# mLSTM layers: the entries beyond the diagonal cleared by GpSimd in the decays, in place of a mask added to the logits on TensorE

## What was changed

The mask tile, its bf16 copy and the bf16 identity go, with one DMA and two ScalarE copies at each block's start, and so do the two mask matmuls of every head. After ScalarE's exponent, GpSimd sets the entries with t > s of both diagonal blocks (256 columns) of the head's decay tile to zero by one `affine_select` in place, and VectorE's product waits for that instead of for the exponent. GpSimd's program is laid out like ScalarE's: the first four heads, and then head n + 4 ahead of the steps of row n + 1.

```diff
@@ GpSimd
-            for row in schedule(POOL_STEPS, POOL_ENDS, nh):
-                for what, which in row:
+            def clear_future(n):
+
+                decay_ready.wait(pool, n, 1)
+                both = decay[:, n % (2 * QUAD)].rearrange("p (i s) -> p i s", s=P)[:, 0:3:2, :]
+                pool.affine_select(both, both, [[0, 2], [1, P]], ALU.is_ge, 0.0, base=0,
+                                   channel_multiplier=-1).then_inc(cleared.sem, 1)
+
+            table = schedule(POOL_STEPS, POOL_ENDS, nh)
+            for what, which in table[0]:
+                step(what, which)
+            for n in range(QUAD):
+                clear_future(n)
+            for n in heads:
+                if n + QUAD < B * nh:
+                    clear_future(n + QUAD)
+                for what, which in table[n + 1]:
                     step(what, which)
+            for what, which in table[-1]:
+                step(what, which)
@@ TensorE, logits(n)
-                pe.matmul(ps_m[:, S:W], a_parts[:, par, P:S], selb[:, r, 0:P], start=False, stop=False,
-                          skip_group_check=True)
-                for at in (0, S):
-                    last = pe.matmul(ps_m[:, at:at + P], identb[:], lowerb[:], start=False, stop=True,
-                                     skip_group_check=True)
-                last.then_inc(m_ready.sem, 1)
+                pe.matmul(ps_m[:, S:W], a_parts[:, par, P:S], selb[:, r, 0:P], start=False, stop=True,
+                          skip_group_check=True).then_inc(m_ready.sem, 1)
@@ ScalarE, start
-            act.wait_ge(weights_in, 48)
-            act.activation(identb[:], ident[:], ACT.Copy)
-            act.activation(lowerb[:], lower[:], ACT.Copy)
+            act.wait_ge(weights_in, 32)
@@ VectorE, combine(n)
-                decay_ready.wait(dve, n, 1)
+                cleared.wait(dve, n, 1)
```

More of the change, by code:

```diff
@@ L1108, in mlstm_phase @@
         selb = m.sb("selb", [3 * PART_ROWS, R, S], BF16)
-        identb = m.sb("identb", [P, P], BF16)
-        lower = m.sb("lower", [P, P])
-        lowerb = m.sb("lowerb", [P, P], BF16)
         ones = m.sb("ones", [R, S])
@@ L1208, in mlstm_phase @@
         decay_ready = Tally(m.sem("decay_ready"), 1)
+        cleared = Tally(m.sem("cleared"), 1)
         c_ready = Tally(m.sem("c_ready"), 1)
@@ L1271, in _ @@
             sp.dma_start(sel[:], w["sel"]).then_inc(weights_in, 16)
-            sp.dma_start(lower[:], w["lower"]).then_inc(weights_in, 16)
             sp.dma_start(ow[:], w["ow"].broadcast_to([P, D])).then_inc(weights_in, 16)
@@ L1453, in logits @@
                           skip_group_check=True)
-                pe.matmul(ps_m[:, 0:S], a_parts[:, par, 0:P], selb[:, r, :], start=False, stop=False,
+                pe.matmul(ps_m[:, 0:S], a_parts[:, par, 0:P], selb[:, r, :], start=False, stop=True,
                           skip_group_check=True)
-                pe.matmul(ps_m[:, S:W], a_parts[:, par, P:S], selb[:, r, 0:P], start=False, stop=False,
-                          skip_group_check=True)
-                for at in (0, S):
-                    last = pe.matmul(ps_m[:, at:at + P], identb[:], lowerb[:], start=False, stop=True,
-                                     skip_group_check=True)
-                last.then_inc(m_ready.sem, 1)
+                pe.matmul(ps_m[:, S:W], a_parts[:, par, P:S], selb[:, r, 0:P], start=False, stop=True,
+                          skip_group_check=True).then_inc(m_ready.sem, 1)
             def weigh(first):
@@ L1779, in _ @@
                 step(what, which)
-            dve.wait_ge(weights_in, 48)
+            dve.wait_ge(weights_in, 32)
             dve.tensor_scalar(owg[:], ow[:], 1.0 if plus_one else 0.0, gate, ALU.add, ALU.mult).then_inc(owg_ready, 1)
@@ L2518, in program @@
             lambda a, b: mlstm_phase(nc, "m1", a, b, t["ctx"], t["ctxT"], consts,
-                                     {k: t["m1_" + k] for k in ("gates", "ib", "fb", "ow", "sel", "lower")}, 1, 8,
+                                     {k: t["m1_" + k] for k in ("gates", "ib", "fb", "ow", "sel")}, 1, 8,
                                      False),
@@ L2530, in program @@
             lambda a, b: mlstm_phase(nc, "m3", a, b, t["ctx"], t["ctxT"], consts,
-                                     {k: t["m3_" + k] for k in ("gates", "ib", "fb", "ow", "sel", "lower")}, 3, 4,
+                                     {k: t["m3_" + k] for k in ("gates", "ib", "fb", "ow", "sel")}, 3, 4,
                                      True),
@@ L2575, in _mlstm @@
         gates[:, i, FG_ROW + i * nh:FG_ROW + (i + 1) * nh] = wf.T
-    t, s = np.arange(P)[:, None], np.arange(P)[None, :]
     return {
@@ L2581, in _mlstm @@
         prefix + "sel": np.tile(np.eye(PART_ROWS, 2 * nh, dtype=np.float32), (3, 1)),
-        prefix + "lower": np.where(t > s, np.float32(-1e30), np.float32(0)),
     }
```

## What the kernel has to compute

```python
diff = cs[..., :, None] - cs[..., None, :]          # cs: running sum of the log forget gates
log_fg_mat = jnp.where(mask, diff, -jnp.inf)        # mask: lower triangle, t <= s
log_D = log_fg_mat + ig[..., None, :]
max_log_D = jnp.max(log_D, axis=-1, keepdims=True)
D = jnp.exp(log_D - max_log_D)                      # the decays
qk = jnp.einsum('bhsd,bhtd->bhst', qh, kh) / jnp.sqrt(jnp.float32(dh))
C = qk * D
normalizer = jnp.maximum(jnp.abs(C.sum(-1, keepdims=True)), jnp.exp(-max_log_D))
h = jnp.einsum('bhst,bhtd->bhsd', C / (normalizer + EPS), vh)
```

## The kernel as it stood

| | |
|---|---|
| time, median of 3 runs | 2517.09 us (2512.86 to 2525.19) |
| profiled execution | 2518.54 us, its span 2516.6 us |
| busy share of the span | TensorE 64%, VectorE 35%, ScalarE 25%, GpSimd 18% |
| heads of m1, logits from | 614.4 us |
| heads of m3, last decay at | 2107.8 us |
| 660 to 680 us (m1): busy TensorE, VectorE, ScalarE, GpSimd | 13.81, 9.87, 7.54, 8.78 us |
| granted TensorE clock there, and at 680 to 700 us | 1.00, 0.74 |

### Profiler output for the unedited kernel

How to read it: one execution, slowest core, us unless ns; L and a number is a source line. 1 busy time by engine, 2 the same in 40 slices (tenths; PEclk the granted TensorE clock), 3 DMA queues, 4 the chain that set the end, 5 groups by cost and what they waited for, 6 DMA issues and landing times. The chain is left out here.

```text
span 2516.6 us, 32902 instructions
## 1 busy us (share of the span) xinstructions
PE 1620.2 (64%) x10962; PEld 1246.2 (50%) x10964; DVE 883.7 (35%) x2338; ACT 625.7 (25%) x1273; POOL 443.5 (18%) x583
## 2 busy tenths in 40 slices
PE   1687772553774399999963777736893565308881
PEld 1344330232453399999952444335883343307770
DVE  2666656883454111111114444330001353610002
ACT  1244331222441011111101443402331231002220
POOL 2321200001244200000023221021002134240004
PEclk8777775665786599999986888857997576559996
DMA  6554302113002388860037544016986200127884
GB/s 191 121 98 84 69 10 73 38 36 118 5 14 82 154 315 312 318 245 26 22 113 177 111 80 75 15 57 245 305 296 210 84 9 26 40 74 257 266 264 153
DMA packets 171249, 326.08 MB, mean 130 GB/s; under 512 B 19680, under 2 KB 129376, under 8 KB 155616
## 3 DMA queue, kind: packets, MB, share of 16 engines
q1 hardware_dynamic: 150464, 294.84, 38.2%
q0 software_dynamic: 6144, 16.79, 2.0%
q10 hardware_dynamic: 14544, 13.24, 1.5%
HBM read 266.21 MB, written 58.59 MB: 129 GB/s over the span
## 5 line engine op out<-in xcount | busy, mean ns | idle before, releaser
L2258 PE MATMUL f_experts_ps_a<-f_experts_xT,f_experts_wup 128*128 128x128 f32 x2608 | 330.8, 283 | 9.0 <-issue 8.6
L2258 PEld LDWEIGHTS f_experts_ps_a<-f_experts_xT,f_experts_wup 128*128 128x128 f32 x2608 | 316.4, 198 | 12.2 <-issue 11.4
L2269 PE MATMUL f_experts_ps_y<-f_experts_wdown,f_experts_hT 128*128 128x256 f32 x1304 | 301.9, 382 | 3.6 <-issue 2.2
L2269 PEld LDWEIGHTS f_experts_ps_y<-f_experts_wdown,f_experts_hT 128*128 128x128 f32 x1304 | 240.7, 191 | 34.8 <-issue 2.5
L2404 POOL DMA_INDIRECT f_sum_y<-y_sorted,f_routing_slot x64 | 64.4, 1006 | 884.2 <-PEq L2370 865.6
L2347 DVE TENSOR_TENSOR f_experts_hT<-f_experts_ps_b,f_experts_act_out 128x512 f32<-128x512 f32 x78 | 54.0, 692 | 403.9 <-ACT f_experts_act_out L2303 403.9
L453 PE MATMUL a_ps_t<-a_q_stack,a_k_stack 99*128 99x256 bf16 x512 | 117.3, 321 | 89.6 <-DMA a_q_stack<-m_parts 52.1
L2258 PE MATMUL f_experts_ps_b<-f_experts_xT,f_experts_wup 128*128 128x128 f32 x1248 | 153.1, 276 | 0.0
L2242 PE MATMUL f_experts_ps_x<-all_ident,f_experts_x 128*128 128x128 f32 x202 | 42.8, 294 | 165.7 <-DMA f_experts_x<-x_sorted 165.4
L2258 PEld LDWEIGHTS f_experts_ps_b<-f_experts_xT,f_experts_wup 128*128 128x128 f32 x1248 | 146.8, 193 | 0.0
L2426 DVE SCALAR_TENSOR_TENSOR f_sum_x<-f_sum_y,f_routing_weight,f_sum_x 128x256 f32<-128x256 f32 x64 | 26.8, 481 | 316.0 <-DMA f_sum_y<-y_sorted,f_routing_slot 315.9
(11 more groups left out here) (285 smaller groups left out, 2648.9 us busy)
## 6 DMA issues: line engine op xcount, KB each, us to landing
f_experts_wup<-in_f_experts SPq DMA_DIRECT2D x46, 1024.0 KB, 6.9
f_experts_wdown<-in_f_experts SPq DMA_DIRECT2D x24, 1024.0 KB, 5.0
f_experts_wdown<-in_f_experts SPq DMA_DIRECT2D x23, 1028.0 KB, 5.9
f_experts_wup<-in_f_experts SPq DMA_DIRECT2D x46, 512.0 KB, 7.3
f_experts_wup<-in_f_experts SPq DMA_DIRECT2D x78, 256.0 KB, 4.4
f_experts_wdown<-in_f_experts SPq DMA_DIRECT2D x39, 512.0 KB, 5.0
f_experts_x<-x_sorted SPq DMA_DIRECT2D x101, 128.0 KB, 4.9
y_sorted<-f_experts_y ACTq DMA_DIRECT2D x101, 128.0 KB, 4.7
```

Of the source, the lines that this page charges most:

```text
L2258: last = pe.matmul(bank[:, half, f * P:(f + 1) * P], wup[:, wset, half, at:at + P], xT[:, par, k, :], start=(k == 0), stop=(k == KC - 1))
L2269: last = pe.matmul(ps_y[:, par, 0:D], hT[:, par, f * P:(f + 1) * P], wdown[:, wset, f * D:(f + 1) * D], start=(f == 0), stop=(f == FC - 1))
```

## Expected

Inside the mLSTM blocks no engine was full; TensorE's program order and the hand-over of the one logits bank set the pace. Saving 9 us less 1 us for the clears left 8 us: 2509 us, range 2498 to 2521 us.

## On the chip

Run time stayed within half a per cent, up by 0.32%.

The changed kernel is slower: 2523.19 us against 2516.5 us before (medians of 20 runs each), ratio 1.0032 with a 95% interval of 1.0018 to 1.0045, some 8 us by the ratio. The forecast was 8 us the other way, 2509 us in a range up to 2521.

What follows compares the result with a forecast made beforehand.

Steps and rivals of the forecast that it cites:

- The mask costs TensorE 0.12 to 0.21 us a head: On TensorE, the pair of mask matmuls ends 0.12 to 0.21 us later; about 0.15 us over 96 heads, at most 14 us.
- Some 9 us of that lie on the path: In the mLSTM blocks, some 60% of TensorE's at most 14 us saving was taken to shorten the run, 9 us.
- A clear takes 0.6 to 0.7 us and GpSimd keeps room: On GpSimd, each 256-column clear takes 0.6 to 0.7 us, some 5 us a batch in m1 on 8.8 of 20 us.
- Being four heads ahead hides the added step, and 1 us covers the rest: Decays made four heads before the product hide most of the clear; block starts and clears behind other GpSimd steps cost 1 us.
- The strongest way to slower, GpSimd overfull by clears of 1.5 us: In m1, 12 us more a batch overfills GpSimd; products and group norm wait 2 us a batch, about 2530 us; slower 0.14.

## Afterwards

### Why the prediction was wrong

The main cause of the loss: the clear was put on GpSimd four heads ahead, in front of the steps that GpSimd already had, and there it waits for an exponent that does not exist yet. GpSimd takes its instructions in order, so the two small instructions of the layer norm behind it start 3.0 us late at a quad's start in m3 (their data are ready at 2011.55 us in both traces; they start at 2011.71 before and at 2014.71 us after), and VectorE and then TensorE wait for their result: in m3 VectorE waited 13.0 us for it instead of 4.7, and TensorE's weight loads 12.3 instead of 4.5 us for what VectorE makes of it. With those two instructions alone put ahead of the clear, the ratio to the kernel before went from 1.0032 to 0.9999 (0.9981 to 1.0016); with the clears three heads ahead instead of four, to 0.9985 (0.997 to 1.0001). Trainium Architecture — The Big Picture of the Trainium skill says, under "Inside one NeuronCore", that each engine has its own instruction stream and engines meet only through semaphores; the trace agrees, 53.2 us of GpSimd's time in m3 were spent at the clears' semaphore with other work behind it.

Point by point:

- **The mask costs TensorE 0.12 to 0.21 us a head: right for m3, not seen in m1.** In m3, at about the same granted clock, its busy time fell from 88.93 to 83.10 us in a stretch with the logits of 28 heads, 0.21 us a head. In m1, with 64 of the 96 heads, it did not fall.
- **Some 9 us of that lie on the path: not refuted, not confirmed.** Adding the mask back beside clears four heads ahead cost 0.0012 (1.0044 against 1.0032), about 3 us. Beside clears three heads ahead it cost 0.0040 (1.0025 against 0.9985), about 10 us. The intervals are too wide to say more than that it is worth between these. With the clears three heads ahead, where VectorE's wait for the layer norm's root in m3 is back at 4.6 us, the whole change stood some 4 us below the kernel before, not 8, and its interval just reaches no gain at all.
- **A clear takes 0.6 to 0.7 us and GpSimd keeps room: right in kind, too dear.** It took 0.41 us (median), and GpSimd was busy 81.68 of 154.70 us in m1. The estimate was scaled from an addition with two inputs. The GPSIMD Engine Reference of the Trainium skill, under "Engine selection", has operations with two inputs about twice as slow as VectorE's and those with one near line rate; the trace agrees, 1264 ns for 512 columns with two inputs on GpSimd and 692 ns on VectorE, 407 ns for the clear's 256 columns with one input and 410 ns for VectorE's normalising of as many.
- **Being four heads ahead hides the added step, and 1 us covers the rest: this is the step that failed.** The forecast asked whether the product would wait for a clear that stands behind other steps. It did not ask what waits behind the clear. The distance that hides the clear from VectorE is what made it wait on ScalarE, 58 times and 122.8 us in all, and that wait is handed on to everything after it in GpSimd's order. In place of 1 us, the change lost 0.0047, some 12 us, against the same instructions with a distance of three.
- **The strongest way to slower, GpSimd overfull by clears of 1.5 us: the right side and the wrong mechanism.** With clears of one column of each block instead of 128 (0.19 us each) in the same place and the mask kept, the ratio was still 1.0035. An engine that is 53% busy can hold the others up.
- **The clock was not in the sum.** In m1 the mean granted clock fell from 0.83 to 0.76, and TensorE's busy time was 109.65 us (108.14 before) with 120 matmuls fewer in the stretch. In the eight traces, one execution each and not all on one chip, the clock over the heads of m1 was 0.83 to 0.87 with the mask kept and 0.76 to 0.81 without it. So there a lower clock goes with the missing matmuls, and what they saved TensorE was paid back in part or wholly. Lack of matmuls alone does not explain how far it fell: without the mask and with the clears three heads ahead it was 0.81 and TensorE busy 103.13 us. Nor does the loss need a lower clock: with the mask kept beside clears four heads ahead the ratio was 1.0044 at 0.790 over whole executions, the same as before; the heads of m3 took 144.00 us (137.50 before), those of m1 151.23 us (150.77 before).

What stays open: how much the clears' own work costs where nothing waits behind them. With the mask kept and clears three heads ahead, whole clears gave 1.0025 and clears of one column 0.9985, but four heads ahead the same difference was 0.0009 with overlapping intervals. How the 3.9 us that the heads of m1 lost divide between late steps and the clock was not separated either: they shrank to 0.5 us with the mask kept at a clock of 0.86, and to 0.7 us without the mask and with the layer norm's two instructions first, at 0.78.

### What to carry to other kernels

When an instruction is added to an engine with room, look at what it waits for and at what stands behind it in that engine's order, not only at its length and the engine's load. Running ahead is for the engine that makes the data; a helper on another engine should come only as early as its consumer needs it, here three heads ahead instead of four, or stand behind the steps whose data are ready first. To price such a change, find in the trace of before when the data of each step in that order get ready: idle time in front of a step is what lets it start at once.

### What the runs showed of the hardware

A clear beside it slowed one VectorE operation: in m1 the group norm's scaling, two inputs from SBUF, took 692 ns on average before, 851 to 891 ns in the five kernels with whole clears, four heads ahead or three, and 692 ns again in the two with clears of one column. VectorE's groups over the heads of m1, before:

```profile
L1752 DVE TENSOR_TENSOR m_hs<-m_hn,m_grstd 128x512 f32<-128x512 f32 x6 | 4.2, 692 | 8.5 <-POOL m_grstd L1328 8.3
```

and in the changed kernel:

```profile
L1759 DVE TENSOR_TENSOR m_hs<-m_hn,m_grstd 128x512 f32<-128x512 f32 x6 | 5.3, 882 | 11.3 <-POOL m_grstd L1325 11.3
```

SBUF — State Buffer of the Trainium skill, under "SBUF: two separate sides", says that a VectorE operation with two SBUF inputs and a GpSimd one take a shared pair of ports by an exclusive lock; the trace agrees in kind, with 190 ns more an operation, less than one clear of 407 ns, and no run shows whether it is a lock. Six of them make 1.1 us in m1.
